# A Mamba-2 block with a LoRA feed-forward on eight cores: the opening's transfers and roots in another order

## The chip, the cores and the metric

The kernel runs on the 8 cores of one Trainium2 chip, without any exchange between them. Each core has its own TensorE (PE), VectorE (DVE), ScalarE (ACT), GpSimd (POOL) and SyncE (SP), and 16 DMA engines. The metric is the device time in microseconds (us) of the slowest core.

## The reference, cut to what matters

Two sequences of 512 tokens with 512 channels go through a state-space block and a feed-forward layer, each followed by a layer norm. The part at issue is the first line of the block, the RMS norm and what feeds on it:

```python
h = x * jax.lax.rsqrt(jnp.mean(x * x, axis=-1, keepdims=True) + EPS) * norm_w
proj = jnp.einsum('bsd,od->bso', h, in_proj_w)      # gate, hidden, B, C, and dt (128 columns)
...
dt = jax.nn.softplus(dt + dt_bias)
A = -jnp.exp(A_log)
A_full = A[None, None, :] * dt                       # cumulated over each chunk of 128 tokens
```

After it come a causal convolution of four taps, the chunked state-space product, a gated group norm, the output projection, the residual and the layer norm, and then the feed-forward layer, a matrix plus two low-rank corrections.

## The kernel before

Each core computes 128 of the 1024 tokens, and recomputes for them the window of up to three chunks of 128 tokens ahead in its sequence. So every core loads four chunks of x (`px`, 128 tokens x 512 channels, 256 KB each) and all weights (73 MB in all).

The stream after the opening is a loop over 8 groups (`g`) of 10 weight tiles (`t`), all written out by hand for each engine: a tile of the input projection (`rawc`, 256 KB) arrives by SP, ACT rounds it to its high part `wch` (`split_tile`), POOL computes the rest `wcl` (`tile_lo`), and PE multiplies in three products (`project`, `split3`, L368 to L370). ACT and DVE then apply the four taps of the convolution. Gate and output weights are split the same way.

Everything is ordered by semaphores and by the order in which each engine's program is written. Every engine executes its own instructions strictly in that order.

The opening, in the order of the chain:

- SP issues the transfers of chunks 0 and 2 of x and ACT those of 1 and 3 (`s_win[c]`). Behind its two, SP issues weight tiles 0 and 1, `dt_bias` and `a_log` (`s_dtb`), the 1 MB `lora_a`, tile 2, the tables (`s_const`), tile 3 and more. POOL issues four small ones: the identity (`s_id`), `norm_w` (`s_nw`), `rank_sel` and `lora_gate`.
- ACT squares each chunk with an accumulating output (L788, `ssx`, `s_ssx`). The accumulator is read by a short instruction of its own behind each square. Then ACT copies x twice over into `acc` (L791), splits tiles 0 and 1, and computes exp of `a_log` (L795, `expa`).
- POOL takes for each chunk by itself the inverse root, in two instructions of one column: add (L1192), power of -0.5 (L1194), `s_rx`.
- DVE scales each chunk by its root (L1030, `xn`, which lies in `hd`).
- PE transposes each chunk in four instructions (L589, with the identity `id_sb`) and issues two idle products behind each chunk (`keep_clock`, L580). Ahead of the first it issues 14 of them.
- ACT copies the four banks with the weight `nw` to `hTh` (L799), and DVE computes the rest `hTl` (L1036). PE can now compute tile 0, which holds the columns of dt (`project(0)`).
- ACT splits tile 2 and takes the absolute value of the first product (L803). DVE evaluates softplus as a polynomial, from L1042 to its last step at L1053. From there the decays are cumulated, transposed and used by everything else.

Of the kernel before, what the change touches and what calls it, by code (L numbers as in the profile page):

```python
# [26 lines left out]
ALU = mybir.AluOpType  # L27
ACT = mybir.ActivationFunctionType

P = 128  # L30
# [4 lines left out]
NC = SEQ // P  # L35
PRE = NC - 1
# [37 lines left out]
def build(nc, x, live, lora_gate, norm_w, w_tiles, w_gate, conv_tab, dt_bias, a_log, w_out,  # L74
          ffn_w, ffn_b, lora_a, lora_b, lora_as, lora_bs, ident, causal, rank_sel, cs_scr, ecs_scr, out):
    with ExitStack() as ctx:
        def sb(name, shape, dt=F32):
            return ctx.enter_context(nc.sbuf_tensor(name, shape, dt))

        def sem(name):  # L80
            return ctx.enter_context(nc.semaphore(name))
# [6 lines left out]
        id_sb = sb("id_sb", [P, P])  # L88
        tri = sb("tri", [P, P])
        ctab = sb("ctab", [P, NG * CVC])  # L90
        nw = sb("nw", [P, KD])
        dtb = sb("dtb", [P, 1])
        alog = sb("alog", [P, 1])
        expa = sb("expa", [P, 1])
        alive = sb("alive", [P, PRE])
        tails = sb("tails", [P, PRE])
        nhalf = sb("nhalf", [P, 1])
        epsv = sb("epsv", [P, 1])
        ssx = sb("ssx", [P, NC])
        rx = sb("rx", [P, NC])  # L100
# [8 lines left out]
        acc = sb("acc", [P, D])  # L109
        rsel = sb("rsel", [P, RANK])  # L110
        lg = sb("lg", [P, KD])
# [30 lines left out]
        px = sg[:, :, :].rearrange("p a n -> p (a n)").rearrange("p (c d) -> p c d", c=NC)  # L142
# [16 lines left out]
        s_const, s_id, s_nw, s_dtb, s_mix = (sem(n) for n in "s_const s_id s_nw s_dtb s_mix".split())  # L159
        s_win = [sem(f"s_win{c}") for c in range(NC)]  # L160
        s_nh, s_ssx, s_px, s_rx, s_xn, s_xT, s_hTh, s_hTl = (
            sem(n) for n in "s_nh s_ssx s_px s_rx s_xn s_xT s_hTh s_hTl".split())
        s_expa, s_abs, s_e, s_relu, s_poly, s_v1, s_ones, s_cs, s_tail = (
            sem(n) for n in "s_expa s_abs s_e s_relu s_poly s_v1 s_ones s_cs s_tail".split())
        s_ecs, s_dec, s_dtd, s_tq, s_tmq, s_scr, s_escr, s_acc0 = (
            sem(n) for n in "s_ecs s_dec s_dtd s_tq s_tmq s_scr s_escr s_acc0".split())
# [29 lines left out]
        def need(engine, signal, count):  # L196

            if count > 0:
                engine.wait_ge(signal, count)
# [67 lines left out]
        def _(sp):  # L267
            def load_tile(m):

                if m > NTILES:  # L270
                    return
                need(sp, wc_lo, m - NRAW + 1)
                sp.dma_start(rawc[:, m % NRAW, :], w_tiles[m]).then_inc(ld_c[m % NRAW], 16)
# [30 lines left out]

            for c in range(0, NC, 2):
                sp.dma_start(px[:, c, :], x[c]).then_inc(s_win[c], 16)
            load_tile(0)
            load_tile(1)
            sp.dma_start(dtb[:, :], dt_bias).then_inc(s_dtb, 16)
# [354 lines left out]
        def _(act):  # L664
            def split_tile(m):

                if m > NTILES:
                    return
                act.wait_ge(ld_c[m % NRAW], 16 * (m // NRAW + 1))
                need(act, proj, m - NW + 1)  # L670
                nc.scalar.copy(wch[:, m % NW].rearrange("p k n -> p (k n)"), rawc[:, m % NRAW, :]  # L671
                               ).then_inc(wc_hi, 1)
# [110 lines left out]

            for c in range(1, NC, 2):
                act.dma_start(px[:, c, :], x[c]).then_inc(s_win[c], 16)
            for c in range(NC):
                act.wait_ge(s_win[c], 16)
                nc.scalar.activation(conv[:, c, :], px[:, c, :], ACT.Square, scale=D ** -0.5,  # L788
                                     accum_out=ssx[:, c:c + 1]).then_inc(s_ssx, 1)

            nc.scalar.activation(acc[:, :], px[:, PRE, :], ACT.Copy, scale=2.0).then_inc(s_acc0, 1)  # L791
            split_tile(0)
            split_tile(1)
            act.wait_ge(s_dtb, 32)
            nc.scalar.activation(expa[:, :], alog[:, :], ACT.Exp).then_inc(s_expa, 1)  # L795
            act.wait_ge(s_nw, 16)
            act.wait_ge(s_xT, 1)
            for k in range(KD):
                nc.scalar.activation(hTh[:, k, :], bank[k][:, :], ACT.Copy, scale=nw[:, k:k + 1]  # L799
                                     ).then_inc(s_hTh, 1)  # L800
            split_tile(2)
            act.wait_ge(proj, 1)
            nc.scalar.activation(pe_, bank[0][:, :], ACT.Abs, bias=dtb[:, 0:1]).then_inc(s_abs, 1)  # L803
# [79 lines left out]
        def _(dve):  # L883
# [142 lines left out]

            V.memset(ygh[:, 0:KD, :].bitcast(F32), 0.0).then_inc(s_idle, 1)
            for c in range(NC):
                dve.wait_ge(s_rx, c + 1)
                V.tensor_scalar(xn[:, c, :], px[:, c, :], rx[:, c:c + 1], None, ALU.mult  # L1030
                                ).then_inc(s_xn, 1)
            V.memset(ones, 1.0).then_inc(s_ones, 1)
# [127 lines left out]
        def _(pool):  # L1160
            G = nc.gpsimd
# [28 lines left out]
            def inverse_root(dst, src, before, step, at):  # L1190

                G.tensor_tensor(dst, src, epsv[:, 0:1], ALU.add).then_inc(before, 1)  # L1192
                pool.wait_ge(before, at)
                return G.tensor_tensor(dst, dst, nhalf[:, 0:1], ALU.pow).then_inc(step, 1)  # L1194
# [32 lines left out]
                if slot == 1:  # L1227
                    add_parts(g, 0)

            for dst, src, landed in ((id_sb, ident, s_id), (nw, norm_w, s_nw),  # L1230
                                     (rsel, rank_sel, s_mix), (lg, lora_gate, s_mix)):
                pool.dma_start(dst[:, :], src).then_inc(landed, 16)
            G.memset(nhalf[:, :], -0.5).then_inc(s_nh, 1)
            G.memset(epsv[:, :], EPS).then_inc(s_nh, 1)
            pool.wait_ge(s_nh, 2)
            for c in range(NC):
                pool.wait_ge(s_ssx, c + 1)
                inverse_root(rx[:, c:c + 1], ssx[:, c:c + 1], s_px, s_rx, c + 1)
            pool.wait_ge(s_xn, NC)
            tile_lo(0)  # L1240
            tile_lo(1)
# [122 lines left out]
```

## Time and profile before

| | |
|---|---|
| three timed runs | 459.97, 462.88, 463.36 us; median 462.88 us |
| the profiled execution | 461.65 us |
| its span, slowest core (core 4) | 459.9 us, so 1.75 us lie around it |
| spans of the eight cores | 456.3 to 459.9 us |
| PE, DVE, ACT, POOL busy | 95%, 73%, 70%, 71% |
| HBM read | 72.38 MB, 158 GB/s over the span |

The span runs from the first to the last instruction of a core. The time is that of the slowest core, so a change in the opening counts by what it does to the core that is last.

### The profile page before, as it was taken

To read this page: it belongs to the slowest core of one execution; us is meant where nothing else is said; L and a number is where in the kernel's file an instruction comes from. 1 tells how busy PE (TensorE), PEld (TensorE's weight loads), DVE (VectorE), ACT (ScalarE), POOL (GpSimd) and SP (SyncE) were. 2 spreads that over 40 slices of the span, in tenths; PEclk is the share of its full clock that TensorE was granted. 3 is DMA by queue.
4 is the path that set the end of the run, shared out by engine and by line. 5 is a ranking of instruction groups with operands and counts; after the bars stand their busy time and mean duration, and the time that the engine had idled before them with its cause. 6 is when DMAs were issued, how large, how long until landed. Compare 5 with 4: busy or idle time off the path is not lost.

```text
span 459.9 us, 7339 instructions; the slowest of 8 cores (456.3 to 459.9 us)
## 1 busy us (share of the span) xinstructions
PE 438.1 (95%) x2492; PEld 360.5 (78%) x2492; DVE 335.1 (73%) x523; ACT 322.1 (70%) x548; POOL 326.3 (71%) x217
## 2 busy tenths in 40 slices
PE   6887999999999999999999999999999999999874
PEld 5645678888888888888888888888888888888752
DVE  2595598767886679667885798668876788667973
ACT  4536659758966698668965797659964896669630
POOL 5518533957895879857995889677995789577841
PEclk9999999999999999999999999999999999999999
DMA  8925964366455554457556644446436745651100
GB/s 196 303 98 162 310 143 151 116 229 182 138 162 191 159 172 144 129 193 187 156 162 226 166 159 146 176 147 197 138 114 229 183 138 165 224 133 52 48 23 23
DMA packets 33044, 73.25 MB, mean 159 GB/s; under 512 B 3472, under 2 KB 12064, under 8 KB 31600
## 3 DMA queue, kind: packets, MB, share of 16 engines
q1 hardware_dynamic: 32592, 72.18, 50.5%
q10 hardware_dynamic: 288, 0.52, 0.6%
q8 instruction: 20, 0.33, 0.3%
q0 software_dynamic: 128, 0.09, 0.2%
q14 instruction: 16, 0.13, 0.1%
HBM read 72.38 MB, written 0.39 MB: 158 GB/s over the span
## 4 chain that ended last, share of the span: by engine, by line
PE 80%; DVE 7%; DMA 4%; ACT 3%; issue 3%; POOL 1%; SPq 1%; POOLq 0%; DVEq 0%; ACTq 0%
PE bank L368 20%; PE bank L370 19%; PE bank L369 19%; PE bank L454 8%; PE bank L422 5%; PE bank L468 3%; DMA rawc<-w_tiles 3%; PE bank L489 1%; DVE conv L896 1%; DVE sg L1049 1%; PE bank L413 1%; DMA rawg<-w_gate 1%; POOL wgl L1175 1%; DVE ysv L957 1%; PE bank L559 1%
## 5 line engine op out<-in xcount | busy, mean ns | idle before, releaser
L896 DVE SCALAR_TENSOR_TENSOR conv<-bank,ctab,conv 128x511 f32<-128x511 f32 (+3 forms) x240 | 170.0, 708 | 60.5 <-ACT conv L706 53.6
L1168 POOL TENSOR_TENSOR wcl<-rawc,wch 128x512 fp32r<-128x512 f32 x81 | 109.2, 1349 | 68.7 <-ACT wch L671 59.5
L368 PE MATMUL bank<-hTh,wch 128*128 128x512 f32 (+1 forms) x324 | 127.5, 394 | 4.8 <-POOL wcl L1168 2.1
L370 PE MATMUL bank<-hTh,wcl 128*128 128x512 f32 (+1 forms) x324 | 123.4, 381 | 0.0
L369 PE MATMUL bank<-hTl,wch 128*128 128x512 f32 (+1 forms) x324 | 122.6, 378 | 0.0
L706 ACT ACTIVATE conv<-bank,ctab 128x512 f32<-128x512 f32 x80 | 59.6, 745 | 69.8 <-PE bank L370 69.8
L1181 POOL TENSOR_TENSOR wol<-rawo,woh 128x1024 fp32r<-128x1024 f32 x30 | 76.4, 2547 | 19.5 <-ACT woh L692 19.5
L1175 POOL TENSOR_TENSOR wgl<-rawg,wgh 128x1024 fp32r<-128x1024 f32 x32 | 76.8, 2403 | 9.5 <-ACT wgh L678 7.2
L368 PEld LDWEIGHTS bank<-hTh,wch 128*128 128x128 f32 x324 | 61.0, 188 | 20.2 <-issue 5.5
L370 PEld LDWEIGHTS bank<-hTh,wcl 128*128 128x128 f32 x324 | 61.0, 188 | 12.3
L369 PEld LDWEIGHTS bank<-hTl,wch 128*128 128x128 f32 x324 | 61.1, 189 | 10.3
L671 ACT CAST wch<-rawc 128x512 fp32r<-128x512 f32 x81 | 49.7, 614 | 4.3 <-DMA rawc<-w_tiles 4.3
L454 PE MATMUL bank<-gpast,hd 128*128 128x128 f32 x384 | 45.7, 276 | 0.3 <-DVE hd L913 0.3
L454 PEld LDWEIGHTS bank<-gpast,hd 128*128 128x128 f32 x384 | 44.1, 192 | 0.9 <-DVE hd L913 0.9
L913 DVE TENSOR_TENSOR hd<-bank,tmq 128x512 f32<-128x512 f32 x64 | 43.6, 682 | 0.2 <-PE bank L422 0.2
L721 ACT ACTIVATE conv<-conv 128x512 f32<-128x512 f32 x64 | 40.5, 633 | 0.9 <-DVE conv L896 0.8
L422 PE MATMUL bank<-id_sb,conv 128*128 128x128 f32 x256 | 38.7, 273 | 1.9 <-ACT conv L721 1.9
L422 PEld LDWEIGHTS bank<-id_sb,conv 128*128 128x128 f32 x256 | 31.0, 141 | 9.9 <-DVE hd L913 1.7
L678 ACT CAST wgh<-rawg 128x1024 fp32r<-128x1024 f32 x32 | 33.2, 1040 | 7.6 <-DMA rawg<-w_gate 4.1
L692 ACT CAST woh<-rawo 128x1024 fp32r<-128x1024 f32 x30 | 31.2, 1038 | 0.0
L937 DVE TENSOR_TENSOR dec<-dec,cbm 128x1024 f32<-128x1024 f32 x15 | 22.7, 1550 | 6.9 <-ACT dec L737 6.9
L368 PE MATMUL bank<-woh,ygh 128*128 128x512 f32 x60 | 26.0, 434 | 1.2 <-DVE ygl L984 1.2
(138 smaller groups left out, 645.2 us busy)
## 6 DMA issues: line engine op xcount, KB each, us to landing
rawc<-w_tiles SPq DMA_DIRECT2D x81, 256.0 KB, 3.5
rawg<-w_gate SPq DMA_DIRECT2D x32, 512.0 KB, 4.3
rawo<-w_out SPq DMA_DIRECT2D x30, 512.0 KB, 3.9
dec<-cs_scr SPq DMA_DIRECT2D x8, 1024.0 KB, 6.7
ecsb<-ecs_scr SPq DMA_DIRECT2D x16, 256.0 KB, 5.2
dec<-lora_a SPq DMA_DIRECT2D x1, 1024.0 KB, 12.0
ysv<-lora_b SPq DMA_DIRECT2D x1, 1024.0 KB, 12.0
weff<-ffn_w SPq DMA_DIRECT2D x1, 1024.0 KB, 9.4
```

Of the source, the lines that this page charges most:

```text
L368: nc.tensor.matmul(out_, wh, xh, start=first, stop=False)
L369: nc.tensor.matmul(out_, wh, xl, start=False, stop=False)
L370: return nc.tensor.matmul(out_, wl, xh, start=False, stop=last)
L422: ins = nc.tensor.transpose(o[:, c * P:(c + 1) * P], conv[:, n % NCV, c * P:(c + 1) * P], id_sb[:, :])
L454: ins = nc.tensor.matmul(past_bank(g, h)[:, j * P:(j + 1) * P], hd[:, c, cols], gpast[:, c * P:(c + 1) * P], start=(c == 0), stop=(c == PR ...
L671: nc.scalar.copy(wch[:, m % NW].rearrange("p k n -> p (k n)"), rawc[:, m % NRAW, :]).then_inc(wc_hi, 1)
L706: nc.scalar.activation(conv[:, n % NCV, 0:n_out], proj_bank(n + 1)[:, skip:skip + n_out], ACT.Identity, scale=tab(g, w + TAPS - 1), bias=t ...
L896: V.scalar_tensor_tensor(out=o, in0=i, scalar=tab(g, w + TAPS - 1 - s), in1=o, op0=ALU.mult, op1=ALU.add).then_inc(done, 1)
L913: V.tensor_tensor(hd[:, :, j * P:(j + 1) * P].rearrange("p c (h n) -> p c h n", h=2), o[:, :].rearrange("p (c h n) -> p c h n", c=NC, h=2) ...
L1168: G.tensor_tensor(wcl[:, m % NW].rearrange("p k n -> p (k n)"), rawc[:, m % NRAW, :], wch[:, m % NW].rearrange("p k n -> p (k n)").bitcast ...
L1175: G.tensor_tensor(wgl[:, k, :], rawg[:, q % 2, :], wgh[:, k, :].bitcast(F32), ALU.subtract).then_inc(wg_lo, 1)
L1181: G.tensor_tensor(out_weights(wol, wcl, wgl, q), raw_out(q), out_weights(woh, wch, wgh, q).bitcast(F32), ALU.subtract).then_inc(lo, 1)
```

## The change

Five edits, all in the first 15 us. SP waits until chunk 0 of x has landed before it issues tile 0, and so everything behind. The transfers of identity and `norm_w` move from POOL's queue to ACT's, behind chunks 1 and 3. POOL takes the roots of two chunks in one pair of instructions of two columns, so there are two pairs instead of four, each of which waits for two squares. DVE's four scalings wait for the pair that holds their chunk. On ACT the copy to `acc` and the exp of `a_log`, with its wait for `s_dtb`, move from ahead of the copies to `hTh` to behind them.

```diff
@@ sync
             for c in range(0, NC, 2):
                 sp.dma_start(px[:, c, :], x[c]).then_inc(s_win[c], 16)
+            sp.wait_ge(s_win[0], 16)
             load_tile(0)
             load_tile(1)
@@ scalar
             for c in range(1, NC, 2):
                 act.dma_start(px[:, c, :], x[c]).then_inc(s_win[c], 16)
+            act.dma_start(id_sb[:, :], ident).then_inc(s_id, 16)
+            act.dma_start(nw[:, :], norm_w).then_inc(s_nw, 16)
...
-            nc.scalar.activation(acc[:, :], px[:, PRE, :], ACT.Copy, scale=2.0).then_inc(s_acc0, 1)
             split_tile(0)
             split_tile(1)
-            act.wait_ge(s_dtb, 32)
-            nc.scalar.activation(expa[:, :], alog[:, :], ACT.Exp).then_inc(s_expa, 1)
             act.wait_ge(s_nw, 16)
             act.wait_ge(s_xT, 1)
             for k in range(KD):
                 nc.scalar.activation(hTh[:, k, :], bank[k][:, :], ACT.Copy, scale=nw[:, k:k + 1]
                                      ).then_inc(s_hTh, 1)
+            nc.scalar.activation(acc[:, :], px[:, PRE, :], ACT.Copy, scale=2.0).then_inc(s_acc0, 1)
+            act.wait_ge(s_dtb, 32)
+            nc.scalar.activation(expa[:, :], alog[:, :], ACT.Exp).then_inc(s_expa, 1)
             split_tile(2)
@@ vector
             for c in range(NC):
-                dve.wait_ge(s_rx, c + 1)
+                dve.wait_ge(s_rx, c // 2 + 1)
@@ gpsimd
-            for dst, src, landed in ((id_sb, ident, s_id), (nw, norm_w, s_nw),
-                                     (rsel, rank_sel, s_mix), (lg, lora_gate, s_mix)):
-                pool.dma_start(dst[:, :], src).then_inc(landed, 16)
+            for dst, src in ((rsel, rank_sel), (lg, lora_gate)):
+                pool.dma_start(dst[:, :], src).then_inc(s_mix, 16)
...
-            for c in range(NC):
-                pool.wait_ge(s_ssx, c + 1)
-                inverse_root(rx[:, c:c + 1], ssx[:, c:c + 1], s_px, s_rx, c + 1)
+            for i in range(NC // 2):
+                two = slice(2 * i, 2 * i + 2)
+                pool.wait_ge(s_ssx, 2 * i + 2)
+                G.tensor_tensor(rx[:, two], ssx[:, two], epsv[:, 0:1].to_broadcast([P, 2]), ALU.add).then_inc(s_px, 1)
+                pool.wait_ge(s_px, i + 1)
+                G.tensor_tensor(rx[:, two], rx[:, two], nhalf[:, 0:1].to_broadcast([P, 2]), ALU.pow).then_inc(s_rx, 1)
```

On ACT, from the square of the last chunk to the split of tile 2, the program of before stands as follows (`wch<-rawc` is a split, `hTh` the transposed and weighted x; in brackets what an instruction waits for):

```order
6 L788 ACTIVATE conv,ssx<-sg 128x512 [waits s_win3]
7 L791 ACTIVATE acc<-sg 128x512
8 L671 CAST wch<-rawc 128x512 [waits ld_c0]
9 L671 CAST wch<-rawc 128x512 [waits ld_c1]
10 L795 ACTIVATE expa<-alog 128x1 [waits s_dtb]
11 L799 ACTIVATE hTh<-bank,nw 128x512 [waits s_xT,s_nw]
12 L799 ACTIVATE hTh<-bank,nw 128x512 x3
13 L671 CAST wch<-rawc 128x512 [waits ld_c2]
```

And the same place of the changed kernel:

```order
8 L791 ACTIVATE conv,ssx<-sg 128x512 [waits s_win3]
9 L672 CAST wch<-rawc 128x512 [waits ld_c0]
10 L672 CAST wch<-rawc 128x512 [waits ld_c1]
11 L799 ACTIVATE hTh<-bank,nw 128x512 [waits s_xT,s_nw]
12 L799 ACTIVATE hTh<-bank,nw 128x512 x3
13 L801 ACTIVATE acc<-sg 128x512
14 L803 ACTIVATE expa<-alog 128x1 [waits s_dtb]
15 L672 CAST wch<-rawc 128x512 [waits ld_c2]
```

The copy to `acc` and the exp have moved past the four copies, and the wait for `s_dtb` with them. Both splits still stand ahead of the copies.

On SP, the opening's transfers in the changed kernel (`sg<-x` is x, `dec<-lora_a` the 1 MB factor):

```order
1 L306 DMA sg<-x 128x512 x2
2 L273 DMA rawc<-w_tiles 128x512 [waits s_win0]
3 L273 DMA rawc<-w_tiles 128x512
4 L310 DMA dtb<-dt_bias 128x1
5 L311 DMA alog<-a_log 128x1
6 L312 DMA dec<-lora_a 128x2048
7 L273 DMA rawc<-w_tiles 128x512
8 L315 DMA ctab<-conv_tab 128x528
```

The order is that of before. New is the wait at row 2, behind which every later transfer of SP is queued.

## Rows read from the trace of the kernel before

**Rows 1.** The page: the chain that ended last, by engine.

```profile
PE 80%; DVE 7%; DMA 4%; ACT 3%; issue 3%; POOL 1%; SPq 1%; POOLq 0%; DVEq 0%; ACTq 0%
```

**Rows 2.** Spans of two cores.

```profile
core 1: 458.8 us, clock 0.996
...
core 4: 459.9 us, clock 0.999
```

**Rows 3.** Timeline, DVE: polynomial's last step on cores 1 and 4 (start, duration).

```profile
28.97 0.69 DVE L1053 TENSOR_TENSOR sg<-sg 128x512 f32<-128x512 f32 x1
...
29.98 0.69 DVE L1053 TENSOR_TENSOR sg<-sg 128x512 f32<-128x512 f32 x1
```

**Rows 4.** Timeline of core 4, ACT; in brackets the idle time before and its releaser.

```profile
6.50 0.63 ACT L788 ACTIVATE conv<-sg 128x512 f32<-128x512 f32 x1 [3.54 <-DMA sg<-x]
7.04 0.19 ACT L788 ACTIVATION_READ_ACCUMULATOR conv<-sg 128x1 f32 x1
...
7.65 0.19 ACT L788 ACTIVATION_READ_ACCUMULATOR conv<-sg 128x1 f32 x1
...
9.44 0.19 ACT L788 ACTIVATION_READ_ACCUMULATOR conv<-sg 128x1 f32 x1
...
13.04 0.20 ACT L795 ACTIVATE expa<-alog 128x1 f32<-128x1 f32 x1 [1.24 <-DMA alog<-a_log]
13.15 2.41 ACT L799 ACTIVATE hTh<-bank,nw 128x512 fp32r<-128x512 f32 x4
17.91 0.62 ACT L671 CAST wch<-rawc 128x512 fp32r<-128x512 f32 x1 [2.35 <-DMA rawc<-w_tiles]
18.43 0.68 ACT L803 ACTIVATE sg<-bank,dtb 128x512 f32<-128x512 f32 x1
```

**Rows 5.** Timeline of core 4, POOL and DVE: root and scaling of chunk 0.

```profile
7.38 0.19 POOL L1192 TENSOR_TENSOR rx<-ssx,epsv 128x1 f32<-128x1 f32 x1 [3.64 <-ACT conv L788]
7.64 0.56 POOL L1194 TENSOR_TENSOR rx<-rx,nhalf 128x1 f32<-128x1 f32 x1
...
8.24 0.49 DVE L1030 TENSOR_SCALAR hd<-sg,rx 128x512 f32<-128x512 f32 x1 [6.82 <-POOL rx L1194]
```

**Rows 6.** Timeline of core 4, PE: transposes of chunks 0 and 3.

```profile
8.87 0.63 PE L589 MATMUL bank<-id_sb,hd 128*128 128x128 f32 x4 [2.43 <-DVE hd L1030]
...
11.62 0.61 PE L589 MATMUL bank<-id_sb,hd 128*128 128x128 f32 x4
```

**Rows 7.** Timeline of core 1, ACT and PE.

```profile
8.08 0.19 ACT L788 ACTIVATION_READ_ACCUMULATOR conv<-sg 128x1 f32 x1
...
9.30 0.63 PE L589 MATMUL bank<-id_sb,hd 128*128 128x128 f32 x4 [2.82 <-DVE hd L1030]
...
12.76 2.42 ACT L799 ACTIVATE hTh<-bank,nw 128x512 fp32r<-128x512 f32 x4
...
17.41 0.69 ACT L803 ACTIVATE sg<-bank,dtb 128x512 f32<-128x512 f32 x1 [0.90 <-PE bank L370]
```

**Rows 8.** Windows of core 4: engines busy, PEclk, DMA share, GB/s at the end.

```profile
5.00:8.50 3.50, 1.44 (x7) 0.83 (x5) 0.26 (x1) 1.55 (x5) 0.97 (x4) 1.00 0.95 225
```

**Rows 9.** Timeline of core 4, SP: issues of tiles 0, 1 and tile 2.

```profile
1.66 1.21 SPq L273 DMA_DIRECT2D rawc<-w_tiles  x2
2.92 0.74 SPq L309 DMA_DIRECT2D dtb<-dt_bias  x1
...
5.28 0.69 SPq L273 DMA_DIRECT2D rawc<-w_tiles  x1
```

**Rows 10.** DMA issues of 0 to 30 us: count, KB each, median to landing.

```profile
rawc<-w_tiles SPq DMA_DIRECT2D x8, 256.0 KB, 9.8
```

**Rows 11.** Timeline of core 3, PE: its transposes of chunks 0 and 3.

```profile
8.55 0.99 PE L589 MATMUL bank<-id_sb,hd 128*128 128x128 f32 x4 [1.84 <-DMA id_sb<-ident]
...
12.92 0.60 PE L589 MATMUL bank<-id_sb,hd 128*128 128x128 f32 x4
```

**Rows 12.** Windows of core 3, the same columns as in the windows above.

```profile
9.00:10.00 1.00, 1.00 (x5) 0.89 (x4) 0.13 (x2) 1.00 (x3) 0.74 (x2) 0.50 1.05 288
```

## The prediction

> **What bounds the kernel now.** The page's chain that ended last comes first: 80% of it is TensorE [rows 1], so most of the span is a stream of products that this change leaves alone. What matters is whether the opening shifts that stream as a whole. For this I set the spans of the cores [rows 2] beside the start of the polynomial's last step on each [rows 3]. Core 1 starts it at 28.97 us and ends at 458.8, core 4 at 29.98 and 459.9. The differences are 429.8 and 429.9 us. So the rest of the program takes the same time to 0.1 us wherever the opening ends, and a microsecond won ahead of the polynomial is one won at the end, on that core. The time is the slowest core's, here core 4, and core 1 is only 1.1 us better.
>
> Then the timeline of the opening, for core 4, backwards. The polynomial follows the absolute value (L803), which starts at 18.43, right behind the split of tile 2, which waited for its transfer until 17.91 [rows 4]. The copies to hTh start at 13.15, right behind the exp (L795) that waited 1.24 us for a_log [rows 4]. The last chunk was transposed by 11.62 + 0.61 = 12.23 [rows 6]. So two waits for transfers, of 0.92 us and of some more below, stand on the path of this core behind the transposes, and ahead of them the path is x: it lands at 6.50 [rows 4].
>
> **The change part by part, on core 4.** The sum is made of starts in the profiled execution.
>
> *Roots in pairs.* A chunk's way from the end of its accumulator read to the start of its scaling is 8.24 - (7.04 + 0.19) = 1.01 us [rows 4, 5], and from there to its transposes 8.87 - 8.24 = 0.63 [rows 5, 6]. Chunks are transposed every (11.62 - 8.87) / 3 = 0.92 us [rows 6], with two idle products behind each. Before, chunk 0 goes at once and chunk 3 last. In pairs, chunk 0 waits for the second square, whose read ends at 7.84: transposes from 7.84 + 1.01 + 0.63 = 9.48, and the fourth at 9.48 + 3 x 0.92 = 12.23. From the other side, the second pair is ready at 9.44 + 0.19 = 9.63, which gives chunk 2 at 11.27 and chunk 3 at 12.19. Both say 12.2 against 11.62, **+0.6 us**. So the two roots saved on GpSimd win nothing here: PE's own pace takes their place. The two-column power isn't in the trace. It lies between nothing (the add of one column takes 0.19) and one power more, 0.56 [rows 5]; since its own excess over the add is 0.37, I take 0 in the sum and keep +0.4 for the range.
>
> *Side work behind the copies.* The copies then start 0.05 behind the transposes instead of 0.92: **-0.87 us**. The copy to acc (0.6), the exp (0.2) and the split of tile 2 (0.62) now stand between the copies and the absolute value. From the copies' start to that one core 1 has 17.41 - 12.76 = 4.65 us, released by PE [rows 7]. The copies take 2.41, so 2.2 us are free for 1.4 of work: hidden, with 0.8 to spare, for as long as a_log and tile 2 are there.
>
> *Tiles behind chunk 0.* SP now waits to 6.5 instead of issuing tile 0 at 1.66 [rows 9]. Queued behind it are tile 1, dt_bias, a_log, lora_a, tile 2, the tables, tile 3. What x gains is bounded by bytes: the four chunks are 1.05 MB, and the two tiles 0.52 MB, at 225 GB/s in the stretch where they compete [rows 8] 2.3 us, of which at least half moves after x has landed anyway. So x comes between 0 and 1.2 us earlier; I take **-0.5**, since two of the four chunks are issued by ACT and all four ahead of the tiles.
>
> The Trainium skill ("DMA: Bandwidth & Descriptors", Queues, rings and completion order) says that each DMA engine consumes a ring in order and goes round robin between rings. By that, tiles queued behind chunks 0 and 2 on the same ring take only turns from ACT's ring, and the term would be near 0. No row here shows the rings apart, so it stays a rival (the fourth below) rather than the sum.
>
> *Tile 2.* Before, it set the absolute value: 18.43 - 13.15 = 5.28 against the 4.65 of core 1, so 0.63 us are won if it no longer does, **-0.63**. After: SP passes chunk 0 at 6.5, issues tiles 0 and 1 in 1.21, the three behind in 5.28 - 2.92 = 2.36 [rows 9], and tile 2 at 10.1. Between, 1.8 MB must move (three tiles and 1 MB): at the 225 to 290 GB/s of the windows [rows 8, 12] 6.3 to 8.1 us, counted from some 1.2 us after 6.5, that is 14.0 to 15.8. It is needed 0.62 ahead of the absolute value, at 12.4 + 4.65 - 0.62 = 16.4. Enough, not amply. Everything behind tile 2 on SP's queue comes up to 2 us later too. The first to be needed are the tables, by the first taps of the convolution, which DVE takes up in the midst of the polynomial, that is several us behind the absolute value; tile 3 and lora_b come after. That is their cover, and I count nothing.
>
> *Identity and norm_w on ACT's queue.* Core 4's transposes waited for the scaling, not for the identity [rows 6]; core 3's waited for the identity [rows 11]. It now lands behind chunk 3's share of that queue, as chunk 2's scaling is prepared. Counted 0. Two more issues delay ACT's table load by about 1 us while it idles 3.54 us for x [rows 4]: free. The Trainium skill ("DMA: Bandwidth & Descriptors", Issuing engines are not separate DMA queues) has it that a move between issuing engines saves only issue time; with that the term is 0 as well.
>
> Sum on core 4: 0.61 - 0.87 - 0.5 - 0.63 = **-1.4 us**, its span 458.5. On core 1 there was no wait behind the transposes. Its second read ends at 8.27, so its transposes begin at 8.27 + 1.64 = 9.91 instead of 9.30 [rows 7], +0.6, and with x 0.5 earlier +0.1: 458.9. Core 1 is then the last, and the span falls by 459.9 - 458.9 = **1.0 us**. The profiled execution took 461.65, the median of the timed runs is 462.88, and the three lie 3.4 us apart. Counted from midway between both, 462.3, the forecast is **461.3 us**, 0.2% less: more than nothing, and less than the 1% that a measurement of this kernel can tell.
>
> **The rivals.**
>
> 1. *PE's clock falls before the transposes (slower).* PE idles between its 14 idle products and chunk 0: 1.84 us on core 3, after which the granted clock was 0.50, the lower level of 1.2 GHz [rows 11, 12]; 2.43 on core 4 and 2.82 on core 1 without a fall [rows 6, 7]. Pairs lengthen this gap by 0.6. Where it falls, the transposes of four chunks take 12.92 - 8.55 = 4.37 instead of 2.75, +1.62. On core 1 with no gain of x that is 458.8 + 0.6 + 1.6 = 461.0, **463.4 us**. It decides as soon as one core that is late anyway falls. 15%.
> 2. *Tile 2 late (slower).* Issued at 10.1 and with the opening's median of 9.8 to landing [rows 10], it lands at 19.9, and the absolute value starts at 20.5: +2.1, **464.4 us**. It decides from a landing after 16.4, and then one to one. Against it: the queue is shorter after the wait. 10%.
> 3. *x gains its full 1.2.* Another 0.7 to 0.8: **460.5 us**. 20%.
> 4. *x gains nothing* (the tiles never stood in its way, the outcome of the ring rule): the slowest is core 1 at 459.4, -0.5: **461.8 us**. 20%.
>
> My forecast has 35%.
>
> **How the numbers follow.** The cases lie between 460.5 and 464.4. The low end takes in the full gain of x and the lower of the timed runs, 459.0; the high end rival 1 and the power's 0.4, 464.0; about 2 in 10 lie outside. No case reaches 1%, 4.6 us, in either direction: within 1% 0.94, 0.03 for each side for what I haven't seen.
>
> **What would show it.** In the profile after: chunk 0's transposes about 1.64 us behind the second accumulator read, and a pace of 0.92; hTh's copies within 0.1 of the last transpose, or behind the split of tile 1; the absolute value 4.65 behind them, released by PE; tile 2's split without a wait or with a short one; L1053 to the end 429 to 430 us as before; the power of two columns near 0.6. The prediction is wrong if tiles 0 and 1 land so late that the copies wait for them (after 12 us), if the clock falls on the slowest core, or if the rest of the span doesn't follow the opening one to one.

## The result and the profile after

The changed kernel took **464.85 us** (median of 20 runs; the lowest 462.30), the kernel before 463.16 us in the same session (20 runs). The ratio of the two is 1.0065, 95% interval 1.0047 to 1.0083: 0.65% slower, where 461.3 us and a small gain were forecast, and 0.85 us above the range. The profiled execution took 464.29 us. (In some executions of either kernel the cores of a die ran at a lower clock and the time rose, up to 499 us; the ratios here leave these slow executions out, the medians and lowest times do not.)

First the spans of the cores, which answer to [rows 2]:

```profile
core 0: 460.1 us, clock 0.992
core 1: 456.8 us, clock 0.994
core 2: 457.7 us, clock 0.997
core 3: 456.4 us, clock 0.997
core 4: 462.5 us, clock 0.986
core 5: 456.1 us, clock 0.997
core 6: 462.1 us, clock 0.991
core 7: 457.2 us, clock 0.994
```

Five cores end at 456.1 to 457.7 us. That is not yet a gain: cores 1, 2, 3 and 5 end earlier than in the trace of before, core 7 ends 0.6 later, and core 1, which was to become the last at 458.9 and ends at 456.8, got its chunk 0 at 4.1 us here and at 6.9 before. Three cores are late, and they have the three lowest granted clocks of the eight. The metric sees only the latest one, core 4. The chain that ended last has 82% of TensorE where it had 80 [rows 1]:

```profile
PE 82%; DVE 7%; issue 3%; ACT 3%; POOL 3%; DMA 1%; POOLq 0%; DVEq 0%; ACTq 0%
```

So I read core 4's opening on PE (start, duration, idle time before and its releaser), against [rows 6]:

```profile
1.47 5.30 PE L581 MATMUL bank<-ygh 128*128 128x512 f32 x14 [1.47 <-DVE ygh L1030]
...
9.91 1.08 PE L590 MATMUL bank<-id_sb,hd 128*128 128x128 f32 x4 [3.15 <-DVE hd L1033]
...
11.65 1.06 PE L590 MATMUL bank<-id_sb,hd 128*128 128x128 f32 x4
...
13.36 1.06 PE L590 MATMUL bank<-id_sb,hd 128*128 128x128 f32 x4
...
15.06 0.90 PE L590 MATMUL bank<-id_sb,hd 128*128 128x128 f32 x4
```

Before, the four groups of transposes took 0.6 us each and came 0.92 apart; now they take 1.06 and come 1.7 apart. From the first to the fourth it is 15.06 - 9.91 = 5.15 us instead of 2.75. The work on PE is the same 16 transposes and six idle products; the clock is not. Core 4's windows (PE, PEld, DVE, ACT, POOL busy with counts, then PEclk, DMA share, GB/s), the columns of [rows 8]:

```profile
8.00:9.00 1.00, 0.00 (x0) 0.00 (x0) 0.00 (x0) 0.89 (x5) 0.66 (x2) 0.92 0.11 26
...
9.00:15.00 6.00, 5.09 (x18) 4.28 (x19) 2.04 (x6) 1.79 (x4) 4.50 (x8) 0.50 0.85 256
...
15.00:17.00 2.00, 1.91 (x9) 1.30 (x7) 0.22 (x1) 0.94 (x2) 0.70 (x2) 0.83 0.93 294
```

PE idles from 6.77 to 9.91, and late in that gap (8.8 us by the clock's records) the granted clock falls from full (2.4 GHz) to 0.50 (1.2 GHz). It stays there for 6.8 us, over the whole of the transposes, which are on the path. Core 6 shows the milder form, a low stretch of 3.4 us from 10.2:

```profile
9.71 0.63 PE L590 MATMUL bank<-id_sb,hd 128*128 128x128 f32 x4 [2.30 <-DVE hd L1033]
...
14.05 0.60 PE L590 MATMUL bank<-id_sb,hd 128*128 128x128 f32 x4
```

4.34 us for the same stretch, as on core 3 before [rows 11]. Cores 0, 4 and 6 fell in this way; before it was core 3 alone, which happened not to be the latest.

The rest of core 4's opening on ACT, against [rows 4]:

```profile
6.77 0.63 ACT L791 ACTIVATE conv<-sg 128x512 f32<-128x512 f32 x1 [2.59 <-DMA sg<-x]
...
16.06 2.42 ACT L799 ACTIVATE hTh<-bank,nw 128x512 fp32r<-128x512 f32 x4 [3.69 <-PE bank L590]
18.36 0.65 ACT L801 ACTIVATE acc<-sg 128x512 f32<-128x512 f32 x1
18.88 0.22 ACT L803 ACTIVATE expa<-alog 128x1 f32<-128x1 f32 x1
18.97 0.63 ACT L672 CAST wch<-rawc 128x512 fp32r<-128x512 f32 x1
...
20.69 0.69 ACT L806 ACTIVATE sg<-bank,dtb 128x512 f32<-128x512 f32 x1 [1.08 <-PE bank L371]
```

The side work does what it was moved for. The copies to `hTh` wait for nothing but the transposes; copy, exp and split run behind them; the absolute value comes 20.69 - 16.06 = 4.63 us after the copies start, released by PE. All of it is 2 to 3 us later than before, because the transposes are. The roots in pairs, on POOL and DVE, against [rows 5]; on POOL:

```profile
8.26 0.19 POOL L1241 TENSOR_TENSOR rx<-ssx,epsv 128x2 f32<-128x2 f32 x1 [5.57 <-ACT conv L791]
8.53 0.72 POOL L1243 TENSOR_TENSOR rx<-rx,nhalf 128x2 f32<-128x2 f32 x1
```

and on DVE, with the last step of the polynomial, which answers to [rows 3]:

```profile
9.28 0.88 DVE L1033 TENSOR_SCALAR hd<-sg,rx 128x512 f32<-128x512 f32 x2 [7.87 <-POOL rx L1243]
...
32.25 0.69 DVE L1056 TENSOR_TENSOR sg<-sg 128x512 f32<-128x512 f32 x1
```

From that last step to the end core 4 takes 462.5 - 32.25 = 430.2 us, about the 429.8 and 429.9 of the two cores shown before. It does so although its granted clock fell again, from 43.0 to 46.4. Core 6 does not: its step starts at 30.85, and 462.1 - 30.85 = 431.2. Its windows show a second fall as well, and a later one:

```profile
44.00:48.00 4.00, 2.37 (x11) 1.53 (x11) 3.30 (x8) 3.89 (x8) 4.00 (x3) 0.97 1.09 379
48.00:51.00 3.00, 3.00 (x8) 2.27 (x8) 2.53 (x4) 1.09 (x3) 2.26 (x2) 0.50 0.82 229
51.00:55.00 4.00, 4.00 (x20) 3.27 (x19) 2.75 (x4) 2.25 (x4) 1.29 (x1) 0.98 0.98 295
```

PE is busy 2.37 of 4 us ahead of it, waits mostly for POOL's `wcl` (2.5 us in two waits between 38 and 56), and then does 8 products in 3 us where most other cores of this trace do 15 to 17.

### The profile page after: what moved, and what is told of

The parts are those of the page before. It is cut to its first block, busy times and chain, and to the rows that moved or that the text cites. A ratio compares the mean times of both kernels' runs of the same rounds, so it can differ in the third digit from the quotient of the medians.

```text
span 462.5 us, 7335 instructions; the slowest of 8 cores (456.1 to 462.5 us)
## 1 busy us (share of the span) xinstructions
PE 442.0 (96%) x2492; PEld 364.5 (79%) x2492; DVE 333.8 (72%) x523; ACT 321.4 (69%) x548; POOL 323.1 (70%) x211
## 4 chain that ended last, share of the span: by engine, by line
PE 82%; DVE 7%; issue 3%; ACT 3%; POOL 3%; DMA 1%; POOLq 0%; DVEq 0%; ACTq 0%
PE bank L369 20%; PE bank L371 19%; PE bank L370 19%; PE bank L455 8%; PE bank L423 5%; PE bank L469 3%; POOL wgl L1178 2%; PE bank L490 1%; DVE conv L899 1%; DVE sg L1052 1%; PE bank L414 1%; DMA sg<-x 1%; PE bank L581 1%; DVE ysv L960 1%; PE bank L560 1%
```

## The experiments

They ran in three sessions, each with the kernel before on the same chip: 462.53 us (e1 to e4), 461.33 (e5 to e8), 461.03 (e9 to e12). The column "low cores" is the mean number of cores per execution whose mean granted clock was 0.992 or less, "slowest span" the mean of each execution's longest span. One stretch of 3.4 us at 0.50 brings a core just to this border (core 3 of before has 0.993, core 0 of the change 0.992), so the column misses some cores with a single one and counts those with two or a longer one. Each session had its own chip, and before itself has 1.03, 0.38 and 0.29 on them, so rows of different sessions are set against each other by their ratios.

| run | median us | ratio to before, 95% | low cores | slowest span |
|---|---|---|---|---|
| before, three sessions | 462.53, 461.33, 461.03 | 1 | 1.03, 0.38, 0.29 | 460.60, 459.76, 459.63 |
| the change | 464.85 | 1.0065 (1.0047 to 1.0083) | 2.50 | 463.11 |
| e1 the change, gap filled | 461.96 | 0.9982 (0.9957 to 1.0007) | 0.75 | 460.00 |
| e2 before, gap filled | 460.81 | 0.9970 (0.9946 to 0.9994) | 0.17 | 459.14 |
| e3 the change, single roots | 463.48 | 1.0017 (0.9990 to 1.0044) | 0.92 | 461.35 |
| e4 before + pairs | 464.34 | 1.0025 (0.9994 to 1.0055) | 1.91 | 462.08 |
| e5 the change without SP's wait | 464.62 | 1.0070 (1.0046 to 1.0093) | 1.83 | 462.39 |
| e6 before + SP's wait | 463.26 | 1.0043 (1.0020 to 1.0066) | 1.00 | 461.53 |
| e7 before + side work | 460.75 | 0.9999 (0.9969 to 1.0030) | 0.42 | 459.79 |
| e8 side + identity, filled behind square 0 | 460.95 | 0.9994 (0.9970 to 1.0019) | 0.08 | 459.67 |
| e9 before, gap longer | 462.47 | 1.0038 (1.0013 to 1.0063) | 1.92 | 461.05 |
| e10 before + identity on ACT | 463.84 | 1.0052 (1.0014 to 1.0089) | 2.20 | 462.00 |
| e11 e7, filled behind square 0 | 460.74 | 1.0005 (0.9975 to 1.0036) | 0.08 | 459.41 |
| e12 the change, identity on POOL | 464.81 | 1.0095 (1.0064 to 1.0126) | 2.17 | 463.27 |

### The clock: fill the gap, and lengthen it

**e1, the change with the gap filled**, and **e2, the same on the kernel before**:

```diff
-            keep_clock(14, bank[7])
+            keep_clock(24, bank[7])
```

> The changed kernel with 24 instead of 14 idle products on PE ahead of the first transposes, nothing else. 10 more at 0.22 us end at about 8.6 us instead of 6.4, so PE idles at most 1.3 us before the transposes of a late core (9.9) and not at all on an early one, whose transposes then start up to 1 us later. Theory A (the changed kernel is slower because PE's clock falls in the longer gap, on three of its eight cores): no core shows 0.50 before its transposes, the slowest core's polynomial step L1056 starts near 29.5 us instead of 32.25, and the time is 2 to 3 us below the changed kernel, that is 1 to 1.5 us below the kernel before. Theory B (the later transfers behind SP's wait, or the later half-speed stretch near 40 us, are the loss): no gain, or a loss of up to 1 us.

> The kernel before with 24 instead of 14 idle products. Theory A: the kernel before pays for the falling clock too, on fewer cores (one of eight in its profile), so it gains less than the changed kernel does: 0.5 to 1.5 us. Theory B: no gain, and where the identity and x are early, a loss of up to 0.5 us.

With ten more idle products the changed kernel goes from 1.0065 to 0.9982 of before, and the intervals are apart; the medians differ by 2.9 us, but are of two sessions. Core 4 of e1, the same stretch of PE as above:

```profile
1.47 8.48 PE L581 MATMUL bank<-ygh 128*128 128x512 f32 x24 [1.47 <-DVE ygh L1030]
9.79 0.60 PE L590 MATMUL bank<-id_sb,hd 128*128 128x128 f32 x4
...
12.50 0.60 PE L590 MATMUL bank<-id_sb,hd 128*128 128x128 f32 x4
```

and its window:

```profile
9.00:13.00 4.00, 4.00 (x28) 3.38 (x27) 1.92 (x6) 1.24 (x2) 1.91 (x3) 1.00 0.91 254
```

The first transposes start 0.12 us earlier than in the changed kernel, the fourth 2.56 us earlier. No core of e1's trace was at the low clock in its transposes, and no gap was longer than 0.31 us. (Its slowest cores, 3 and 2, ran from about 52.7 to 67.8 us at a granted clock of 0.81 with PE busy all the while, which is another thing than the falls in a gap:)

```profile
53.00:67.00 14.00, 14.00 (x48) 9.05 (x47) 11.25 (x12) 7.65 (x12) 4.93 (x3) 0.81 0.56 152
```

In e2 the transposes are as clean, and it is the only kernel of the study with its whole interval under 1: the version that beats both. Its gain was measured on the chip where before itself had 1.03 low cores per execution, so on the others it may be less (e11 below).

**e9, the kernel before with six idle products fewer**, which lengthens the gap:

```diff
-            keep_clock(14, bank[7])
+            keep_clock(8, bank[7])
```

> The kernel before with 8 instead of 14 idle products ahead of the first transposes, nothing else. PE's gap grows by 1.3 to 2.6 us with no other change. If the falling clock is a sufficient cause by itself: most cores show 0.50 before or in their transposes, the late ones take 1.6 us more for the four chunks, and the time is 1.5 to 3.5 us above the kernel before. If the gap does not matter: within 0.5 us.

+0.38%, interval above 1, and 1.92 low cores where before had 0.29. Its core 7:

```profile
1.46 3.66 PE L580 MATMUL bank<-ygh 128*128 128x512 f32 x8 [1.46 <-DVE ygh L1027]
9.49 1.09 PE L589 MATMUL bank<-id_sb,hd 128*128 128x128 f32 x4 [4.37 <-DVE hd L1030]
...
12.94 1.05 PE L589 MATMUL bank<-id_sb,hd 128*128 128x128 f32 x4
```

The same picture as core 4 of the changed kernel, made by taking six idle products out. But it is not the gap alone. On all eight cores of this trace the fourth group of transposes starts 4.2 to 5.2 us behind the first (2.75 to 2.78 before, on the cores without a fall), and on five of them the clock column shows 1.00 all the while. Core 1 is one of these:

```profile
7.83 1.11 PE L589 MATMUL bank<-id_sb,hd 128*128 128x128 f32 x4 [2.59 <-DMA id_sb<-ident]
...
13.01 0.60 PE L589 MATMUL bank<-id_sb,hd 128*128 128x128 f32 x4
```

and its window:

```profile
8.00:13.00 5.00, 5.00 (x18) 4.12 (x19) 1.25 (x4) 2.00 (x6) 4.32 (x7) 1.00 1.00 294
```

Its transposes take what they take at 0.50 on core 7. So on these cores PE had not come up to full speed in its eight idle products, and the column does not show that: it also reads 1.00 over the first idle products of core 4 of before, of which the eighth starts 3.15 us behind the first and the fourteenth ends 1.82 us after that. e9 thus shows what the idle products are worth, by two ways at once, a shorter start and a longer gap. For the gap by itself there are the other 13 traces, before and after among them. Of their 104 cores, 66 idled less than 1.8 us ahead of the transposes, and on none of them did the clock fall there; 38 idled 1.8 to 3.6 us, and it fell on 20. Among these, a longer gap did not make the fall likelier (12 of 23 under 2.5 us, 8 of 15 over), but the long form of 6.8 us came only behind gaps of 2.8 us and more (2.82, 3.05, 3.15, 3.18). Before and the change have four such cores each in their traces, with 1.84 to 2.83 and 2.30 to 3.15 us; one fell and three fell.

### Which edit lengthens the gap

**e4, before with the roots in pairs only; e3, the change with single roots** (waits and code as before):

```diff
-                dve.wait_ge(s_rx, c + 1)
+                dve.wait_ge(s_rx, c // 2 + 1)
...
-            for c in range(NC):
+            for i in range(NC // 2):
```

> The kernel before with the roots in pairs alone. If the pairs are the cause: slower than before by 1 to 3 us, PE's gap 0.6 us longer on late cores, and more cores with 0.50 before their transposes. If SP's wait or the moved identity is the cause: within 0.6 us of before.

> The changed kernel with one root per chunk as before; wait, identity and side work stay changed. Theory A with the pairs as its cause: chunk 0's transposes start 0.6 us earlier on a late core, the gap of PE is as long as before, the clock falls on fewer cores, and the time is 1.5 to 3 us below the changed kernel, at or below the kernel before. If the pairs are not the cause: within 0.6 us of the changed kernel.

Pairs alone: 1.0025, an interval that just takes in 1, but 1.91 low cores against 1.03. Without pairs the change comes from 1.0065 to 1.0017, and the slowest span from 463.11 to 461.35, though these are of two sessions. Of the three edits taken out of the change one at a time (e3, e5, e12) this is the only one whose interval then lies below the change's own. In its trace two cores still fell, in gaps of 1.92 and 2.10 us. Core 5 of e4 shows the mechanism once more:

```profile
9.84 0.63 PE L589 MATMUL bank<-id_sb,hd 128*128 128x128 f32 x4 [2.39 <-DVE hd L1030]
...
14.19 0.60 PE L589 MATMUL bank<-id_sb,hd 128*128 128x128 f32 x4
```

4.35 us for the four, and a second low stretch at 47.9: this core needs 431.5 us from the last step of the polynomial on, and ends at 462.6.

**e10, before with identity and `norm_w` on ACT's queue; e12, the change with both back on POOL's**:

```diff
+            act.dma_start(id_sb[:, :], ident).then_inc(s_id, 16)
+            act.dma_start(nw[:, :], norm_w).then_inc(s_nw, 16)
...
-            for dst, src, landed in ((id_sb, ident, s_id), (nw, norm_w, s_nw),
```

> The kernel before with identity and norm_w on ACT's queue alone. My step counted 0. The two runs without SP's wait say otherwise: there the identity landed at 8.6 to 10.0 us, and at 7.5 to 8.8 with it. So the identity is expected at 9 to 10 us, PE waits for it on every core, its gap is about 1 us longer, and the time is 1 to 2 us above the kernel before. Rival: within 0.5 us.

> The changed kernel with identity and norm_w back on POOL's queue; wait, pairs and side work stay. With SP's wait the identity landed before it was needed on late cores, so moving it back should change nothing: within 0.7 us of the changed kernel, that is 2 to 3.5 us above the kernel before. If the identity on ACT's queue is part of the loss here too: 1 us or more below the changed kernel.

The edit that I had counted at zero has the largest ratio of the four single edits, 1.0052 (their intervals overlap). The identity lands at 8.75 to 9.84 us in e10 where it landed at 7.5 to 8.7 before, and PE waits for it on seven of the eight cores. Its core 7 on PE:

```profile
9.49 1.11 PE L589 MATMUL bank<-id_sb,hd 128*128 128x128 f32 x4 [2.82 <-DMA id_sb<-ident]
...
14.67 0.99 PE L589 MATMUL bank<-id_sb,hd 128*128 128x128 f32 x4
```

and on DVE, where chunk 0 had long been scaled:

```profile
5.73 0.49 DVE L1032 TENSOR_SCALAR hd<-sg,rx 128x512 f32<-128x512 f32 x1 [4.32 <-POOL rx L1196]
```

The scaling was done at 6.22 there, ahead of the end of the idle products at 6.67, and PE stood from then until 9.49 for the identity: the whole gap is the identity's. But e12 is no better than the change (1.0095 from six runs, its interval overlaps the change's own). In the change, where SP's wait holds the tiles back, the identity lands at 7.5 to 8.8 us, 0.3 to 0.6 behind the last chunk of x. In e12 it lands at 6.8 to 8.5, but the transposes wait for the scaling either way, as on its slowest core 2:

```profile
9.93 0.63 PE L590 MATMUL bank<-id_sb,hd 128*128 128x128 f32 x4 [2.40 <-DVE hd L1031]
...
14.27 0.60 PE L590 MATMUL bank<-id_sb,hd 128*128 128x128 f32 x4
```

**e6, before with SP's wait only; e5, the change without it**:

```diff
+            sp.wait_ge(s_win[0], 16)
             load_tile(0)
```

> The kernel before with SP's wait alone. If the wait costs: 0.5 to 1.5 us slower, with tile 2 landing after 17 us on the cores whose chunk 0 lands after 6 us, and the absolute value more than 5 us behind the copies there. If it does not: within 0.5 us of before, and x no earlier than before.

> The changed kernel without SP's wait for chunk 0; pairs, identity and side work stay changed. If the falling clock behind the pairs is the whole loss: still 1 to 2 us slower than before, as with the pairs alone (464.3 us median). If the wait has its own part, which the run with single roots (463.5, still slower than before) suggests, through tile 2 that lands at 17.4 us instead of 15: 1 us or more below the changed kernel, and tile 2 back near 15 on late cores.

The wait costs 0.43% alone, and x comes no earlier for it: the last chunk landed at 7.8 to 8.7 us on the four late cores of e6, against 8.1 to 8.5 before. Core 2 of e6, on ACT:

```profile
11.78 0.62 ACT L672 CAST wch<-rawc 128x512 fp32r<-128x512 f32 x1 [0.90 <-DMA rawc<-w_tiles]
...
13.50 0.20 ACT L796 ACTIVATE expa<-alog 128x1 f32<-128x1 f32 x1 [1.10 <-DMA alog<-a_log]
13.61 2.41 ACT L800 ACTIVATE hTh<-bank,nw 128x512 fp32r<-128x512 f32 x4
17.14 0.62 ACT L672 CAST wch<-rawc 128x512 fp32r<-128x512 f32 x1 [1.12 <-DMA rawc<-w_tiles]
...
19.83 0.69 ACT L804 ACTIVATE sg<-bank,dtb 128x512 f32<-128x512 f32 x1 [2.07 <-PE bank L371]
```

Tile 1, a_log and tile 2 each come late, one behind the other: the fourth transposes start at 11.39 and the copies only at 13.61. Against this the side work's move is a remedy, since the exp no longer stands ahead of the copies. The 6.22 us from the copies to the absolute value, however, are not tile 2's but PE's, whose clock fell from 15.3 to 18.7 us on this core (products of 0.63 us instead of 0.39); on the three other late cores it is 4.61 to 4.66, so the more than 5 that I expected didn't show. And core 2 is not the last. Cores 5 and 7 are, at 462.5 and 462.4, with an early fall and one at 47.5 each. Without the wait the change is as slow as with it (1.0070 to 1.0065), by another way: the identity lands at 8.6 to 10.0 behind competing tiles, and five of eight cores fall in that trace. So the wait saves the identity's delay, and as much is lost again; late tiles are my reading of where.

### The side work, and what it is worth once the clock holds

**e7, before with the copy to `acc` and the exp behind the copies to `hTh`**:

```diff
-            nc.scalar.activation(acc[:, :], px[:, PRE, :], ACT.Copy, scale=2.0).then_inc(s_acc0, 1)
...
+            nc.scalar.activation(acc[:, :], px[:, PRE, :], ACT.Copy, scale=2.0).then_inc(s_acc0, 1)
+            act.wait_ge(s_dtb, 32)
+            nc.scalar.activation(expa[:, :], alog[:, :], ACT.Exp).then_inc(s_expa, 1)
```

> The kernel before with the copy to acc and the exp behind the copies to hTh, nothing else. My step says that the late cores no longer wait for a_log: 0 to 0.9 us faster, the copies start right behind the last transpose or behind the split of tile 1. The rival says that tile 1's split holds the copies anyway: within 0.3 us.

No difference, 0.9999 (0.9969 to 1.0030). The interval is wider than the gain at issue, since 0.9 us are 0.2%, so this doesn't say that the move is worth nothing. Six of its eight cores end at 455.6 to 457.7, but core 5 fell in a gap of 3.05 us and ends at 461.9. What the move gives the other cores doesn't count while such a core is last.

**e8, the change without pairs and without SP's wait, and e11, e7's kernel, both with the gap filled from the first square on**:

```diff
             keep_clock(14, bank[7])
+            pe.wait_ge(s_ssx, 1)
+            keep_clock(6, bank[7])
```

> Single roots, no wait of SP, identity on ACT's queue, side work behind the copies, and PE's gap filled: 14 idle products, a wait for the first square, 6 more. It takes away both suspected causes and keeps the two edits that I hold for harmless or good. Expected 1.5 to 2.5 us below the kernel before, 0.5 to 1 us below the kernel before with 24 idle products (460.8), no core at 0.50 before its transposes. If the fill of 24 was as good as it gets: about equal to that one.

> The kernel before with the side work behind the copies and PE's gap filled (14 idle products, a wait for the first square, 6 more); transfers and roots as before. If the fill is what was missing in the version with the identity on ACT (460.95, no better than before), and the identity's delay ate its gain: 1 to 2 us below the kernel before and 0 to 0.5 below the plain fill of 24, since early cores are not held up. If no fill helps at the median: within 0.5 us of before.

Both hold the clock (0.08 low cores per execution) and neither beats before by more than the interval (0.9994, 1.0005). In e8 the identity at 8.55 to 9.97 sets the transposes. In e11 the slowest span is 0.2 us under before's, of the 0.9 that the side work was to give; two of its executions had single slow cores (466.1 and 463.4 us), and two of e8 as well (463.7 and 463.8), for which I have no cause. The gain of 1 to 2 us that I expected of both didn't show.

## Why the prediction was wrong, point by point

- **The step that failed** is the one that took the pairs' +0.6 us and the gap ahead of the transposes as a plain delay, with the fall of the clock as rival 1 at 15%. The rival was what happened, on the core that sets the time. I set one core at 1.84 us with a fall against two at 2.43 and 2.82 without [rows 6, 7, 11] and took 15%. One fall in three such gaps, on a chip where the worst of eight cores counts, spoke for more. On core 4 the sum had the absolute value at 18.43 - 1.39 = 17.04 us, and it came at 20.69: of these 3.65 us, 2.4 lie between the first and the fourth transposes and 0.3 in the fourth themselves, which is the fall, and 0.9 ahead of the first, which is x that came no earlier (0.8) and the power (0.16). Shown: e1 (fill the gap, 1.0065 to 0.9982), the 20 falls in 38 long gaps and none in 66 short ones, and over all 14 kernels the slowest span goes with the number of low cores: 459.1 to 459.8 us for every kernel with 0.42 or fewer, 461.05 to 463.3 for every one with 1.8 or more.
- **Rival 1 was undersized.** It took core 3's 1.62 us for the fall. Core 4 lost 5.15 - 2.75 = 2.4, since its low stretch lasted 6.8 us and not 3.4. And the rival's time, 463.4, went by core 1's opening; the measured 464.85 is 1.45 above it. The high end of the range was also summed too high: rival 1 with the power's 0.4 is 463.8, not 464.0.
- **"The rest of the span 1:1"** held for core 4 (430.2) and failed for core 6 (431.2), and for core 5 of e4 (431.5), by the second fall at 47 to 48 us. I had tested it on two cores, neither with such a fall, and even there it is not good to 0.1 us: the eight cores of before lie between 428.7 and 429.9. In the same 13 traces six cores fell at 47 to 48 us, all six after an early fall, and took 431.2 to 431.6 for the rest; 23 fell at 37 to 43 and took 428.8 to 430.3, little more than the 428.2 to 429.9 of the cores without any.
- **Identity on ACT, counted 0: wrong.** e10 puts it at +0.52% by itself, though e12 wins nothing back in the change. I had written that the Trainium skill ("DMA: Bandwidth & Descriptors", Issuing engines are not separate DMA queues) gives 0 as well, since such a move saves only issue time. The measurement differs: the 64 KB queued behind ACT's two 256 KB chunks, with SP's tiles under way, landed at 9.28 us in the mean of e10's eight cores, against 8.25 before. 0.4 us of this is the later issue, at 1.67 instead of 1.27.
- **Roots in pairs, +0.6: about right as a delay.** On core 4 the second read ends at 8.11 (next row), and the first transposes start 1.80 behind it, against 1.64 forecast. The power of two columns takes 0.72 us, against 0.56 for one before [rows 5]: that is the 0.16 between them, and it lies between the bounds. (The powers of the later chunks took 0.69 to 0.70 with one column too.) That the two roots saved on POOL win nothing is as forecast.

```profile
7.92 0.19 ACT L791 ACTIVATION_READ_ACCUMULATOR conv<-sg 128x1 f32 x1
```

- **Side work behind the copies, -0.87: right on the core, not seen in the median.** The copies start within 0.1 us of the last transposes' end, and the absolute value 4.63 later. In e7 it shows no gain, and 0.9 us would be inside its interval.
- **x earlier, -0.5: too much.** On the three late cores chunk 3 landed at 7.7 to 8.4 us, against 8.1 to 8.5 on the late cores before: 0 to 0.4. Core 4's first square even starts at 6.77 instead of 6.50 [rows 4]. This is nearer to rival 4, by which x gains nothing.
- **Tile 2, landing forecast for 14.0 to 15.8: late.** It landed at 16.98 on core 4 and 18.17 on core 6. On core 4 the late transposes hid it; on core 6 its split waited 0.41 us, and the absolute value came 4.67 behind the copies, still released by PE:

```profile
18.19 0.62 ACT L672 CAST wch<-rawc 128x512 fp32r<-128x512 f32 x1 [0.41 <-DMA rawc<-w_tiles]
19.42 0.69 ACT L806 ACTIVATE sg<-bank,dtb 128x512 f32<-128x512 f32 x1 [0.61 <-PE bank L371]
```

  With the clock held it does bite: on two of the late cores of e1, tile 2 at 17.4 and 18.0 put the absolute value 5.04 and 5.13 behind the copies. Rival 2's 19.9 was too late, and its mechanism is worth 0.4 to 0.5 us there and 1.2 at most in e3 (core 0: 12.13 to 17.94), not 2.1.

**What stays open.** Which of two cores with like gaps falls: 1.84 us fell before and 2.82 did not, 3.05 fell in e7. So also how much of the loss comes from more falls and how much from the longer ones, which only the traces tell apart. Why the later fall comes at 37 to 43 us on some cores and at 47 to 48 on others, and costs about 2 us only there. How much of e6's loss is late tiles and how much clock. And why the single edits (+0.25, +0.43, +0.52%) add up to 1.2% where all together cost 0.65%. That SP's wait frees the identity's way is shown by its landing, 7.5 to 8.8 us with the wait and 8.6 to 10.0 without it (e5); what this is worth in time is not shown.

## What to carry to other kernels

Where TensorE idles ahead of work on the path, look at the granted clock in that gap on every core and run, before pricing any edit that makes the gap longer, and set the durations of the products beside it, since the column can read 1.00 at half speed. Idle products up to the moment the data is there are cheap insurance (here 0.8% of the changed kernel, and 0.3% of the one before). Where the metric is the slowest of many cores, ask of a gain whether it falls on the core that is last, and of a risk how often one of eight draws it. For a small transfer on which the first real work waits, look at what stands ahead of it in its queue: 64 KB landed 1 us later here behind two transfers of 256 KB.

## What the runs showed of the hardware

- In the gap ahead of the transposes, or in them, a fall of the granted clock to 0.50 lasted 3.4 us on most cores, and 6.8 on core 4 of the change, core 5 of e5 and e7, core 7 of e9 and e10. Outside e9 it came behind 20 of 38 gaps of 1.8 us and more, and behind none of 66 shorter ones.
- PE's first products ran at half speed although the clock column reads 1.00 there: on core 4 of before the eighth idle product starts 3.15 us behind the first, and the fourteenth ends 1.82 us after that.
- The first chunk of x lands either at 3.9 to 4.4 us or at 5.2 to 7.4, and on the same core it is now the one, now the other (core 1: 6.9 before, 4.1 after).
- On GpSimd the power takes 0.55 to 0.70 us with one column and 0.70 to 0.83 with two, the add 0.19 either way. So most of it does not grow with the columns; that is what pairs save, and it wasn't on the path.
